# Four whole test steps beside the first product instead of five, twelve beside the second, and jump hints at the head of each engine's program

## What was changed

The test steps beside the first product are now steps 0, 1, 2 and 3, at tiles 10, 11, 13 and 14, and VectorE runs a whole step (`symmetric`, `scaled`) behind the tile's low half. Beside the second product steps 4 to 13 run at output tiles 0 to 9, and steps 14 and 15 at tile 10. The small computation of the weight's deviation moves from tile 8 to tile 10, its quantising from tile 10 to tile 12, with one pass of VectorE over the weight fewer; the two small matmuls that serve it move one tile back each. The `jump_ahead` marks go from the last stretch of each engine's program to its first line.

```
+CHECKS_FIRST = {10: 0, 11: 1, 13: 2, 14: 3}
+CHECKS_SECOND = [(n,) for n in range(4, 14)] + [(14, 15)]
...
 def _(sp):
+    jump_ahead(sp)
...
     sp.dma_start(bv_raw, a["b_v"]).then_inc(S("bv_in"), 16)
-    jump_ahead(sp)
...
 # ScalarE, first product (the same marks move on the other four engines)
     v2_high(i)
-    if HT < i <= HT + CHECKS_EARLY:
-        squared(i - HT - 1)
+    if i - 1 in CHECKS_FIRST:
+        squared(CHECKS_FIRST[i - 1])
...
 # ScalarE, second product
-    if m and CHECKS_EARLY + m <= T:
-        squared(CHECKS_EARLY + m - 1)
+    if 0 < m <= len(CHECKS_SECOND):
+        for n in CHECKS_SECOND[m - 1]:
+            squared(n)
...
 # VectorE, weight_steps
+    chained(dve.tensor_scalar(wscale, wscale, WGT_STEPS, None, ALU.mult))
     chained(dve.tensor_scalar(wraw, wraw, wmean, wscale, ALU.subtract, ALU.mult))
-    chained(dve.tensor_scalar(wraw, wraw, 1.0, -1.0, ALU.min, ALU.max))
-    chained(dve.tensor_scalar(wraw, wraw, WGT_STEPS, MAGIC, ALU.mult, ALU.add))
-    dve.tensor_scalar(wq8, wraw, MAGIC, None, ALU.subtract).then_inc(S("wq8"), 1)
+    chained(dve.tensor_scalar(wraw, wraw, WGT_STEPS, -WGT_STEPS, ALU.min, ALU.max))
+    dve.tensor_scalar(wq8, wraw, MAGIC, MAGIC, ALU.add, ALU.subtract).then_inc(S("wq8"), 1)
...
 # VectorE, first product
 for i in range(HT, T):
     first_out(i)
-    if i < HT + CHECKS_EARLY:
-        symmetric(i - HT)
+    if i == HT + 4:
+        weight_steps()
     v2_low(i)
-    if i == HT:
+    if i == HT + 2:
         weight_deviation()
-    if i == HT + 2:
-        weight_steps()
-    if i < HT + CHECKS_EARLY:
-        scaled(i - HT)
+    if i in CHECKS_FIRST:
+        symmetric(CHECKS_FIRST[i])
+        scaled(CHECKS_FIRST[i])
...
 # VectorE, second product
     summed_up(m)
-    if CHECKS_EARLY + m < T:
-        symmetric(CHECKS_EARLY + m)
+    checks = CHECKS_SECOND[m] if m < len(CHECKS_SECOND) else ()
+    for n in checks:
+        symmetric(n)
...
     if m >= 2:
         v3_low(m - 2)
-    if CHECKS_EARLY + m < T:
-        scaled(CHECKS_EARLY + m)
+    for n in checks:
+        scaled(n)
...
 # TensorE: the two small matmuls of the weight's mean and variance
-    if i == HT + 1:
+    if i == HT + 2:
...
-    if i == HT + 2:
+    if i == HT + 3:
```

More of the change, by code:

```diff
@@ L53 @@
 T_BANKS, CI_BANK = (4, 5), 2
-CHECKS_EARLY = 5
+CHECKS_FIRST = {10: 0, 11: 1, 13: 2, 14: 3}
+CHECKS_SECOND = [(n,) for n in range(4, 14)] + [(14, 15)]
 WEIGHTS_AT = (12, 12, 14, 14)
@@ L388, in _ @@
         def _(pool):
+            jump_ahead(pool)
             step = [0]
@@ L475, in _ @@
             for m in range(CT + OWN):
-                if m == CT:
-                    jump_ahead(pool)
                 pool.wait_ge(S("aggr"), T + m + 1)
@@ L486, in _ @@
         def _(act):
+            jump_ahead(act)
             def summed(k):
@@ L665, in attT_out @@
                     .then_inc(S("attT"), 1)
-            jump_ahead(act)
             attended_early(0)
@@ L676, in _ @@
         def _(dve):
+            jump_ahead(dve)
             step = [0]
@@ L1172, in finished @@
                 dve.tensor_scalar(att[i], att[i], mv[:, 0:1], g, ALU.subtract, ALU.mult).then_inc(S("out_made"), 1)
-            jump_ahead(dve)
             attended(0)
@@ L1191, in _ @@
         def _(pe):
+            jump_ahead(pe)
             pe.wait_ge(S("ident_f"), 1)
@@ L1510, in values @@
                     last.then_inc(S("values"), 1)
-            jump_ahead(pe)
             pe.wait_ge(S("wv_low"), 1)
```

## What the kernel has to compute

```
def adjacent_mat(adj):
    adj = adj + eye
    deg = sum(adj, axis=1)
    dinv = where(deg > 0, deg ** -0.5, 0)
    return dinv[:, None] * adj * dinv[None, :]

# layer 0
A = adjacent_mat((adj + adj.T) * 0.5)
x = layernorm(x + (adj @ A) @ x)
# layer 1 attends along edges, layer 2 quantises:
mean, std = weight.mean(), weight.std(ddof=1)
wc = clip((weight - mean) / std / wgt_alpha, -1, 1)
wq = round(abs(wc) * 7) / 7 * sign(wc)
...
```

## Where the time went without the edit

| what | value |
| --- | --- |
| time, median of 3 runs | 399.44 us (398.73 to 401.06) |
| the profiled execution: its time, span of its slowest core (core 5) | 402.7 us, 401.3 us |
| spans of cores 0 to 7 | 398.7, 395.4, 399.2, 392.5, 396.0, 401.3, 398.1, 394.5 us |
| granted TensorE clock of core 5, mean | 0.973 |
| PE, DVE, ACT, POOL busy on core 5 | 361.1, 268.1, 169.1, 65.4 us |
| chain that ended last: PE, DVE, DMA, ACT | 43%, 18%, 16%, 10% |

### Profiler output for the unedited kernel

The page is one execution under the profiler, slowest core; times in us unless marked ns, Lnnn a source line. Parts: engine busy times, 40 slices in busy tenths (PEclk is TensorE's granted clock), DMA queues, the critical chain, the costliest instruction groups (busy, mean ns, idle before and its releaser), DMA issues.

```text
span 401.3 us, 5355 instructions; the slowest of 8 cores (392.5 to 401.3 us)
## 1 busy us (share of the span) xinstructions
PE 361.1 (90%) x2022; PEld 175.2 (44%) x2022; DVE 268.1 (67%) x532; ACT 169.1 (42%) x226; POOL 65.4 (16%) x139
## 2 busy tenths in 40 slices
PE   2688899999999937999999999999998999999891
PEld 1233333344444402444444445553446565555440
DVE  0685655599659067788877756895656573767972
ACT  1655667440714440356435432414234154254440
POOL 5131121300000002121011111012143222000001
PEclk9899899999999986999999999999999999999997
DMA  7999999962480733543531114013646433000001
GB/s 175 323 311 286 323 339 319 325 214 61 122 266 4 182 119 107 184 140 121 148 127 67 61 60 131 28 41 117 168 149 189 187 134 121 28 0 2 0 2 58
DMA packets 16209, 57.58 MB, mean 143 GB/s; under 512 B 2201, under 2 KB 2993, under 8 KB 12978
## 3 DMA queue, kind: packets, MB, share of 16 engines
q1 hardware_dynamic: 12530, 45.12, 36.4%
q0 software_dynamic: 1344, 7.87, 5.6%
q10 hardware_dynamic: 2304, 4.20, 2.7%
HBM read 52.45 MB, written 4.73 MB: 142 GB/s over the span
## 4 chain that ended last, share of the span: by engine, by line
PE 43%; DVE 18%; DMA 16%; ACT 10%; issue 5%; POOL 4%; SPq 1%; DVEq 0%; POOLq 0%; ACTq 0%
PE psum L1223 23%; PE psum L1322 9%; DMA arena<-in_x 8%; ACT big L491 5%; DMA arena<-in_adj 5%; PE psum L1255 3%; DVE arena L704 2%; DMA arena<-in_adjT,arena 2%; DVE big L709 2%; DMA arena<-in_W_qT 2%; DVE arena L769 2%; PE psum L1382 1%; PE psum L1507 1%; PE psum L1435 1%; POOL small L421 1%
## 5 line engine op out<-in xcount | busy, mean ns | idle before, releaser
L1223 PE MATMUL psum<-big 128*128 128x512 f16 x768 | 174.2, 383 | 9.1 <-DVE big L709 9.1
L1223 PEld LDWEIGHTS psum<-big 128*128 128x128 f16 x768 | 74.4, 99 | 98.4 <-DVE big L709 11.8
L1208 PE MATMUL psum<-big 128*128 128x512 f16 x256 | 60.3, 394 | 9.5 <-DVE big L694 9.5
L1322 PE MATMUL psum<-big 128*128 128x512 f16 x256 | 58.7, 379 | 0.4 <-DVE arena L985 0.4
L1208 PEld LDWEIGHTS psum<-big 128*128 128x128 f16 x256 | 24.9, 101 | 44.8 <-DVE big L694 15.2
L1322 PEld LDWEIGHTS psum<-big 128*128 128x128 f16 x256 | 24.2, 98 | 26.6 <-DVE arena L985 0.9
L491 ACT ACTIVATE big<-arena 128x2048 f32<-128x2048 f32 x16 | 30.4, 1900 | 10.2 <-DMA arena<-in_x 10.1
L762 DVE SCALAR_TENSOR_TENSOR arena<-arena 128x2048 f32<-128x2048 f32 (+15 forms) x16 | 20.5, 1284 | 20.3 <-DMA arena<-in_adj 20.3
L538 ACT ACTIVATE arena<-psum,small 128x512 f32<-128x512 f32 x16 | 11.0, 687 | 53.0 <-PE psum L1255 49.6
L502 ACT ACTIVATE big<-arena,small 128x512 f16<-128x512 f32 x16 | 11.4, 720 | 46.8 <-DVE arena L704 46.8
L434 POOL TENSOR_SCALAR small<-small 128x1 f32<-128x1 f32 x16 | 8.4, 522 | 137.2 <-DVE small L806 137.2
(11 more groups left out here) (225 smaller groups left out, 423.9 us busy)
## 6 DMA issues: line engine op xcount, KB each, us to landing
arena<-in_adj SPq DMA_DIRECT2D x17, 1024.0 KB, 7.8
arena<-in_x SPq DMA_DIRECT2D x16, 256.0 KB, 9.0
x_scratch<-arena ACTq DMA_DIRECT2D x16, 256.0 KB, 3.7
arena<-row_scratch SPq DMA_DIRECT2D x1, 1024.0 KB, 11.5
arena<-in_adjT SPq DMA_DIRECT2D x1, 1024.0 KB, 12.3
big<-in_L_w SPq DMA_DIRECT2D x1, 1024.0 KB, 14.2
arena<-in_W_k SPq DMA_DIRECT2D x1, 1024.0 KB, 5.9
arena<-in_W_qT SPq DMA_DIRECT2D x1, 1024.0 KB, 6.4
```

Of the source, the lines that this page charges most:

```text
L1208: last = pe.matmul(psum[:, j, :], B[:, k, j * P:(j + 1) * P], v1[:, k, h, :], start=(k == 0 and h == 0), stop=(k == T - 1 and h == 1), ski ...
L1223: last = pe.matmul(psum[:, bank(s), :], B[:, k, i * P:(i + 1) * P], v[:, k, h, :], start=(k == 0 and h == 0), stop=(k == T - 1 and h == 1) ...
L1322: last = pe.matmul(psum[:, bank(THIRD + t), :], b_turned(t, k), v3[:, k, h, :], start=(k == 0 and h == 0), stop=(k == T - 1 and h == 1), s ...
```

## A guess before measuring

It took TensorE's wait for low halves at the handover, behind VectorE's wait for a load, as the bound. 399.4 us less about 7, plus 1 for the jump hints, gave 393.5 us; range 390 to 398 us.

## On the chip

New time over old: 0.9851, so faster.

| | before | after |
| --- | --- | --- |
| median on this chip | 400.13 us (398.73 to 401.06, 4 runs) | 395.05 us (392.76 to 404.18, 4 runs) |
| ratio after to before | | 0.9851, 95% interval 0.9813 to 0.9890 |
| spans of cores 0 to 7 in the profiled execution | in the table of before | 387.5, 384.5, 386.3, 387.7, 392.7, 387.8, 388.6, 386.0 us |
| the profiled execution's time beside its longest span | 402.7, 401.3 us | 395.65, 392.7 us |

The kernel is 1.5% faster, about 6 us.

What follows compares the result with a forecast made beforehand.

Steps and rivals of the forecast that it cites:

- What bounded the stage: Handover from first to second product: TensorE lacks tile 12's low half because VectorE sits 10.13 us in step 4's comparison.
- What that wait cost: TensorE's waits at the handover: 9.1 us on core 5, 6.3 us on core 0; about 7 us to be won.
- Why the block was late: Step 4's plain block, asked for only at 130.80 us; after the change step 4 is behind the handover.
- No test step stands between a tile's eviction and its low half: First product's end, after the change: low halves follow evictions directly, part of the about 7 us gain.
- The rest of 2 us at tile 15: Handover: step 3's load, landing 7 to 10 us later, delays tile 15's low half; some 2 of 9.1 us remain.
- TensorE paces that stage and VectorE has slack: Beside the second product: each test step is 128 columns longer, but this was given no cost in the sum.
- The marks of the jump: Hints moved to the programs' head: little cost there, use for the jump at the end unclear; priced at 1 us.

## Review

### Why the prediction was right, and where it was not

The kernel became 1.5% faster (interval of the ratio 0.9813 to 0.9890), as forecast: 395.05 us against 393.5 us, inside 390 to 398 us. The main cause is that TensorE's wait for the last low halves at the handover from the first to the second product is gone: 4.1 to 9.1 us on the eight cores before, none after. On all eight cores the handover, the stretch from the first eviction of the first product to the first eviction of the second, fell from 70.3 to 76.4 us (median 71.8) to 65.4 us. Some words for what follows: each tile of the first product is evicted by VectorE and split into a high and a low half, and the second product needs both of every tile. A test step is a comparison of two blocks loaded into slots of SBUF (`symmetric`), a scaling (`scaled`), both on VectorE, and the squares on ScalarE (`squared`).

- **What bounded the stage** was read rightly: TensorE was held up because VectorE sat 10.13 us ahead of the comparison of test step 4 (core 5; 5.8 to 8.5 us on the others), waiting for a block that was asked for late. This was the wait that counted.
- **What that wait cost** was sized by the waits alone, 9.1 us on core 5 and 6.3 us on core 0, of which about 7 were to be won. It cost more. The handover fell from 76.4 to 65.4 us on core 5, and behind the waits the granted clock had dropped on every core, to 0.50 to 0.62 of 2.4 GHz over the next 4 us. On core 5 TensorE then had 10 matmuls in 4 us and 20 in the 4 us behind them, which the busy times of PE, PEld, DVE, ACT and POOL with their counts, the granted clock as a share, the DMA share and GB/s show:

```profile
153.60:157.60 4.00, 4.00 (x10) 1.48 (x11) 2.87 (x4) 0.00 (x0) 1.15 (x1) 0.50 0.00 0
157.60:161.60 4.00, 4.00 (x20) 1.76 (x18) 3.22 (x6) 0.00 (x0) 0.90 (x2) 0.98 0.53 202
```

So the second product lost time to the handover too. Its stretch from the first to the last eviction was 121.9 to 123.1 us before, and 120.8 us on every core of the three kernels that had at most 2.0 us of this wait and no output tile with two steps.

- **Why the block was late** was the missing link. The prediction blamed the place of the comparison, ahead of the low half, and the fifth step. Behind both stood 6 us of weight work on VectorE between the comparison and the scaling of step 2. It delayed the scaling, that the squares on ScalarE, and those the freeing of the slot that step 4's load needed. Moving only this work two tiles later, in the kernel before, took 391.42 us (ratio 0.9756, interval 0.9675 to 0.9837): on core 6 step 4's blocks were asked for at 123.8 us instead of 130.1 us and VectorE waited 0.32 us for them instead of 6.26 us.
- **"No test step stands between a tile's eviction and its low half"** was not what the gain needed. With the comparison put back ahead of the low half in the changed kernel the handover stayed 65.4 us and the time was 393.43 us. Nor was the lower number of steps: with five whole steps behind tiles 8 to 12 the handover was 66.7 to 67.3 us, and the time 392.69 us. Four early steps alone in the kernel before gave 65.4 us (395.29 us in all), so fewer steps are enough by themselves, and so is the place of the weight's work. For the order this is not shown: the comparisons moved behind the low halves gave 65.5 to 67.8 us (392.74 us in all), but this move also put the weight's work ahead of step 2. Together the edits gain nothing more at the handover than the best of them.
- **The rest of 2 us at tile 15** was a mis-sized term. The prediction gave step 3's plain block 7 to 10 us; in the kernel before, step 4's plain block, asked for within 0.4 us of its partner, took 6.0 to 10.4 us over the cores. Step 3's was asked for at 130.45 us on core 4, 3.35 us behind its partner, and the comparison began at 134.95 us, 4.5 us later (4.5 to 5.4 us on the seven cores where VectorE waited for it). Nothing of TensorE's wait remained.
- **"TensorE paces that stage and VectorE has slack"**, by which the steps beside the second product were priced at nothing, is the step that failed. The second product's stretch rose from 121.9 to 123.1 us (median 122.5) to 123.0 to 126.5 us (median 124.9), although it should have fallen to 120.8 us with the handover's wait gone. The cause is the pair of steps 14 and 15 at output tile 10. Step 15's block can only be asked for when step 14's comparison is done; VectorE waited 3.35 us for it on core 4, GpSimd's setup, which needs the last scaling, began late, and TensorE waited 1.9 us on every core. On five of the eight cores the granted clock fell to 1.2 GHz behind that wait, and on the slowest core 16 matmuls took 5.30 instead of 3.62 us. All four profiled kernels with the pair show the 1.9 us; in those without it that wait is absent. The pair's price is read best in the kernel before with only the number of steps changed, whose stretch was 123.9 to 125.9 us, 3.1 to 5.1 us above 120.8 us. In the changed kernel the excess is 2.2 to 5.8 us, not all of it the pair's: the slowest core also waited 1.5 us for ScalarE earlier in this stretch (and 2.0 us right behind it).
- **The marks of the jump**, the places that the hint for the jump at the end is put at, were priced at 1 us of cost. They gave 0.5% instead: the kernel before with only the marks at the head took 398.00 us (ratio 0.9946, interval 0.9914 to 0.9978), and the changed kernel with the old marks had a ratio of 0.9909. From VectorE's last instruction to the end of the span it is 3.0 us instead of 5.8 to 6.3 us on every core. Some 1.5 us of that return outside the span. Five packets of instructions fewer are moved within the span. The Trainium skill, on the page "Runtime: NRT & Kernel Launch", section "Instruction fetch mechanics", says that a taken branch whose target is not in the instruction memory's current window makes the engine wait for a DMA fetch of it. The fewer packets and the shorter end would fit a fetch that is no longer waited for, but no run here shows the fetch itself, nor why a mark at the head serves better than one near the jump.

In sum, by medians over the cores of the two profiled executions: 6.4 us less at the handover, 2.3 us more in the second product, 1.5 us less at the end make 5.6 us. The stretches ahead of the handover and between the second product and the end differ by 0.8 us each, less than they differ from core to core, and are put down to nothing. Measured were 1.5% of 400 us, 6 us. That the forecast came out so near is in part luck: a gain at the end that it had as a cost, a rest at the handover that did not appear and a clock that it left out stood against a loss in the second product that it had at nothing.

What stays open: in the kernel with only the comparisons moved, the low half that no longer waits and the weight's work that no longer splits step 2 were not separated. The clock's fall behind the 1.9 us wait came on some cores and not on others, and no run explains which.

### What to carry to other kernels

When a load lands late, follow its slot back to the instruction that freed it, and look what other work stands inside the chain that holds the slot: moving 6 us of unrelated work out of such a chain took 391.42 us, the whole rebuilding of the schedule around it 395.05 us (ratios 0.9756 and 0.9851, whose intervals just overlap). Two dependent load-and-use steps put into one turn of a loop can expose the second load's time in flight, even when the blocks are tiny: VectorE waited 3.35 us for a block of 128 x 128. Where one wait can be removed in several ways, try the single edits alone: here the place of the weight's work alone left the second product without a new wait, and the number of steps brought one.

### What the runs showed of the hardware

A place marked for the jump's hint at the head of the programs, nearly the whole span of some 390 us ahead of the jump, shortened the end on every core, from 5.8 to 6.3 us to 3.0 us, and cost nothing visible at the head: the first load of `x` was issued at 1.81 us after, 1.72 us before. The span of the trace does not hold the whole end: the device time exceeded the longest span by 1.3 to 2.0 us with the old marks and by 2.9 to 3.3 us with the new ones. A wait of 1.9 us was followed by a fall of the granted clock from 2.4 to 1.2 GHz on five cores of the changed kernel's profiled execution (0.63 of full clock on the slowest core's mean over the 4 us behind it), and by no fall on the other three, where it stayed at 1.00; in the three other kernels with this wait it fell on five, five and seven cores. Behind the two to four waits at the handover of the kernel before, 4.1 to 9.1 us in sum, it fell on all eight cores.
